# State space: the convolution's last tap formed by ScalarE from PSUM, the accumulator doubled

## The chip, the cores and the metric

The kernel runs on one core of a Trainium2 chip. The metric is the device time of one execution in microseconds, from the runs of the kernel without a profile; lower is better. The profile is of one further execution on the same core.

## The reference, cut to what matters

The reference is one layer of attention, a mixture of experts, a state-space layer and a second mixture of experts, all in float32, over 16 sequences of 512 tokens and 256 features. The change touches only the state-space layer:

```python
u = h @ Win + b_in                      # 256 -> 512 channels
u = u.transpose(0, 2, 1)
u = jax.lax.conv_general_dilated(u, conv_w, window_strides=(1,), padding=[(CONV_D - 1, 0)],
        feature_group_count=D_IN, ...) + conv_b[None, :, None]      # 4 taps per channel
...
def step(hc, u_t):
    hc = jnp.einsum('bdr,drs->bds', hc, A) + u_t[:, :, None] * Bv[None]
    y = jnp.einsum('bds,ds->bd', hc, Cv)
    return (hc, y)
```

For each channel the convolution is a weighted sum of u at the token itself and the three before it, plus a bias. The last tap is that of the token itself. With p for the product h @ Win, the last tap with both biases is `w3 * (p + b_in) + conv_b`, which is also `w3 * p + (w3 * b_in + conv_b)`.

## The kernel before, in words

The layers follow each other as blocks of code, each with its own semaphores. `state_space` is the fourth of six such blocks. Its 512 channels are worked through in QC = 4 chunks of 128 channels (the partitions), in a hardware loop on every engine. The scan over 512 tokens is done as 16 blocks of 32 tokens, with powers of the transition matrices. Within a chunk the work is, in the order of TensorE's instructions:

- For each of the 16 batches b: `project(b)` (line 1553) makes the 128x512 product of the chunk in PSUM bank b % 2 (line 1560), and up to two `square` steps (line 1564) of the matrices follow, 30 in all. Their results go through a ring of six PSUM banks, and `begin` waits until the use six places back has been read. ScalarE reads both: `take(b)` (line 1658) copies the product with the first bias to `upad[:, b % 2]` (line 1662), and `squared` (line 1665) copies the squares to `pw` and `qv` (lines 1677 to 1682).
- O and K (lines 1591 and 1596), two short products.
- R (line 1603): 32 transposes by TensorE of `tbd`, which GpSimd has spread from `qv` (line 1526, recorded as line 1454, the helper's). ScalarE copies them to `rbd` (line 1698).
- S (line 1614): 64 matmuls over `ut`, the transposed convolution of all 16 batches, and `rbd`. They wait for `ut_ready` of the last batch and for ScalarE's last copy of R. ScalarE copies the results (line 1702).
- X (line 1623) in four rounds, each with VectorE's additions (line 1746) and, but for the last, squares; then Y (lines 1639 and 1641), whose results are copied back over `ut` by VectorE (line 1749) and ScalarE (line 1709).

VectorE does the convolution while TensorE projects and squares. For each batch it waits for `u_ready`, forms the last tap with the second bias (line 1721), adds the three other taps one after the other in `acc` (line 1725, a scalar_tensor_tensor), and transposes `acc` in 32x32 blocks to `ut` (line 1730). Each of these five waits for the one before by a semaphore; there is one `acc`. Behind the last batch it turns a table for GpSimd (line 1736). At the end of a chunk it makes 16 output transposes to `yts` (line 1755) before it begins the next chunk's convolution.

GpSimd makes four spreads of 128x2048 per chunk, two of `qv` once the squares of level 4 are read and two of `wo` behind them, and then one of 128x4096.

SyncE loads the rows of batches 0 and 1 of the next chunk, and the chunk's matrices, while X ends; then it stores the 16 outputs, each behind VectorE's transpose of it (line 1505), and only behind these comes the load of batch 2 of the next chunk (line 1481, called in `turn`).

Of the kernel before, what the change touches and what calls it, by code (L numbers as in the profile page):

```python
# [6 lines left out]
P = 128  # L7
# [4 lines left out]
ALU = mybir.AluOpType  # L12
ACT = mybir.ActivationFunctionType
AX = mybir.AxisListType

BATCH, SEQ, D = 16, 512, 256
# [11 lines left out]
CHUNK = 32  # L28
# [4 lines left out]
KW = 4  # L33
GATE, ID, ROW = 2 * D, 2 * D + 1, 2 * D + 4
START = 1
# [1305 lines left out]
def state_space(nc, c, hT_d, win, b_in, conv_w, conv_b, a_bd, at_bd, b_bd, b_col, c_col, yT_d):  # L1341
# [10 lines left out]
    with ExitStack() as ctx:  # L1352
        def sb(name, shape, dt=F32):
            return ctx.enter_context(nc.sbuf_tensor(f"s_{name}", shape, dt))

        def sem(name, software=False):
            s = ctx.enter_context(nc.semaphore(f"s_{name}"))
            primed.append((s, software))
            return s

        win_sb = sb("win", [P, DC, P])
        bias = sb("bias", [P, 2])
        taps = sb("taps", [P, KW])
# [12 lines left out]
        rbd = sb("rbd", [P, CHUNK, P])  # L1376
        hb = sb("hb", [P, 2, DC, SEQ])
        upad = sb("upad", [P, 2, KW - 1 + SEQ])
        acc = sb("acc", [P, SEQ])
        ut = sb("ut", [P, CHUNK, NCH, BATCH])  # L1380
        xs = sb("xs", [P, NPAIR, NCH, BATCH])
        yts = sb("yts", [P, YB, SEQ])
        ps = ctx.enter_context(nc.psum_tensor("s_ps", [P, 8, 512], F32))
# [6 lines left out]
        first_ready = sem("first_ready")  # L1390
        proj_full = sem("proj_full")
        u_ready = sem("u_ready")
        conv_step = sem("conv_step")
        ut_ready = sem("ut_ready")
        ring_full = sem("ring_full")
# [47 lines left out]
        def bank(key):  # L1443
            return 2 + number[key] % 6
# [93 lines left out]
        def _(pe):  # L1538
            pe.wait_ge(zeroed, START + 2)
            with pe.Fori(0, QC) as q:  # L1540
# [12 lines left out]
                def project(b):  # L1553
                    pe.wait_ge(hb_loaded[b % 2], START + 16 * (BATCH // 2) * q + 16 * (b // 2 + 1))
                    if b >= 2:
                        pe.wait_ge(u_ready, START + BATCH * q + b - 1)
                    else:
                        pe.wait_ge(u_ready, START + BATCH * q)
                    for k in range(DC):
                        last = pe.matmul(ps[:, b % 2, :], win_sb[:, k, :], hb[:, b % 2, k, :],  # L1560
                                         start=(k == 0), stop=(k == DC - 1))
                    last.then_inc(proj_full, 1)
# [21 lines left out]
                for b in range(BATCH):  # L1584
                    project(b)
                    for level, g in steps[2 * b:2 * b + 2]:
                        square(level, g)
# [57 lines left out]
        def full(eng, q, key):  # L1645
            eng.wait_ge(ring_full, START + NU * q + number[key] + 1)

        @block.scalar
        def _(act):
            with act.Fori(0, QC) as q:  # L1650
                act.wait_ge(loaded, START + 160 * q + 160)

                act.wait_ge(o_spread, START + q)
                act.activation(pw[:, :, P], cb[:, 0, :], ACT.Copy).then_inc(first_ready, 1)
                act.activation(qv[:, :, CHUNK - 1], cb[:, 1, :], ACT.Copy).then_inc(first_ready, 1)
                act.wait_ge(k_stored, START + 32 * q)

                def take(b):
                    act.wait_ge(proj_full, START + BATCH * q + b + 1)
                    if b >= 2:  # L1660
                        act.wait_ge(ut_ready, START + BATCH * q + b - 1)
                    act.activation(upad[:, b % 2, KW - 1:], ps[:, b % 2, :], ACT.Identity, bias=bias[:, 0:1])\
                       .then_inc(u_ready, 1)

                def squared(level, g):
                    w = 2 ** level if level < 5 else 0
                    a, z = groups[g][0], groups[g][-1] + 1

                    full(act, q, ("Q", level, g) if ("Q", level, g) in number else ("P", level, g))
                    for side in "PQ":  # L1670
                        key = (side, level, g)
                        if key not in number:
                            continue
                        src = ps[:, bank(key), 0:(z - a) * (P + w)].rearrange("p (i n) -> p i n", n=P + w)
                        if side == "P":
                            if w:
                                act.activation(pw[:, a:z, P + w:P + 2 * w], src[:, :, P:], ACT.Copy)
                            last = act.activation(pw[:, a:z, 0:P], src[:, :, 0:P], ACT.Copy)
                        else:
                            if w:  # L1680
                                act.activation(qv[:, a:z, CHUNK - 2 * w:CHUNK - w], src[:, :, 0:w], ACT.Copy)
                            last = act.activation(qv[:, a:z, CHUNK:], src[:, :, w:], ACT.Copy)  # L1682
                        last.then_inc(act_read, 1)

                steps = [(level, g) for level in range(5) for g in range(len(groups))]
                for b in range(BATCH):
                    take(b)
                    for level, g in steps[2 * b:2 * b + 2]:
                        squared(level, g)
                full(act, q, ("O",))  # L1690
                act.activation(wo[:, :, :].rearrange("p i n -> p (i n)"), ps[:, bank(("O",)), :], ACT.Copy)\
                   .then_inc(act_read, 1)
                full(act, q, ("K",))
                act.activation(k_sb[:, :, :].rearrange("p i n -> p (i n)"), ps[0:8, bank(("K",)), :], ACT.Copy)\
                   .then_inc(act_read, 1)
                for n in range(8):
                    full(act, q, ("R", n))
                    act.activation(rbd[:, 4 * n:4 * n + 4, :].rearrange("p i n -> p (i n)"), ps[:, bank(("R", n)), :],
                                   ACT.Copy).then_inc(act_read, 1)
                for n in range(8):  # L1700
                    full(act, q, ("S", n))
                    act.activation(xs[:, 2 * n:2 * n + 2, :, :].rearrange("p i c b -> p (i c b)"),
                                   ps[:, bank(("S", n)), :], ACT.Copy).then_inc(act_read, 1)
                for s in range(3):
                    for g in range(len(groups)):
                        squared(5 + s, g)
                for n in range(1, NPAIR, 2):
                    full(act, q, ("Y", n))
                    act.activation(ut[:, 2 * n:2 * n + 2, :, :].rearrange("p i c b -> p (i c b)"),
                                   ps[:, bank(("Y", n)), :], ACT.Copy).then_inc(act_read, 1)  # L1710

        @block.vector
        def _(dve):
            dve.wait_ge(zeroed, START + 2)
            with dve.Fori(0, QC) as q:
                dve.wait_ge(loaded, START + 160 * q + 160)
                for b in range(BATCH):
                    dve.wait_ge(u_ready, START + BATCH * q + b + 1)
                    dve.wait_ge(ut_ready, START + BATCH * q + b)
                    u = upad[:, b % 2, :]  # L1720
                    dve.tensor_scalar(acc[:, :], u[:, KW - 1:], taps[:, KW - 1:KW], bias[:, 1:2], ALU.mult, ALU.add)\
                       .then_inc(conv_step, 1)
                    for k in range(1, KW):
                        dve.wait_ge(conv_step, START + KW * (BATCH * q + b) + k)
                        dve.scalar_tensor_tensor(out=acc[:, :], in0=u[:, KW - 1 - k:KW - 1 - k + SEQ],  # L1725
                                                 scalar=taps[:, KW - 1 - k:KW - k], in1=acc[:, :],
                                                 op0=ALU.mult, op1=ALU.add).then_inc(conv_step, 1)
                    dve.wait_ge(conv_step, START + KW * (BATCH * q + b) + KW)

                    dve.transpose(ut[:, :, :, b].rearrange("p i c -> p c i"),  # L1730
                                  acc[:, :].rearrange("p (c t) -> p c t", t=CHUNK)).then_inc(ut_ready, 1)

                dve.wait_ge(tc_loaded, START + 16 * GRP * (q + 1))
                dve.wait_ge(t_spread, START + q)
# [442 lines left out]
```

## Time and profile before

| | us |
|---|---|
| median of 3 runs (3412.52 to 3412.7) | 3412.7 |
| the profiled execution, its own time | 3414.67 |
| its span, first to last instruction | 3412.9 |
| TensorE (PE) busy | 2843.8 (83%) |
| VectorE (DVE) busy | 1918.0 (56%) |
| GpSimd (POOL) busy | 1654.0 (48%) |
| ScalarE (ACT) busy | 1480.5 (43%) |
| line 1725, VectorE, 192 tap sums: busy | 183.0 |
| line 1721, VectorE, 64 first taps: busy | 42.9 |
| line 1662, ScalarE, 64 bias activations: busy | 44.1 |

The profile gives each engine's instructions with start and duration, and for idle time the instruction whose semaphore ended it. PEld is TensorE's weight load, which overlaps its matmuls. The mean granted clock of TensorE is 0.92 of its full 2.4 GHz; it has two levels, 0.5 and 1. A line of a row is the line of the kernel; where a helper issues the instruction it is the helper's (1454 for the spreads). Times in rows are from the start of the span.

### The profile page before, as it was taken

Reading aid. Unit: us, or ns where it says so; the run is one execution under the profiler, and the core shown is the slowest. Engines: PE = TensorE matmul, PEld = TensorE weight load, DVE = VectorE, ACT = ScalarE, POOL = GpSimd, SP = SyncE. Lnnn points to the kernel's source line nnn. Section 1 sums busy time; section 2 is a strip of 40 time slices with the busy share of each in tenths; the row PEclk is TensorE's granted clock in tenths of the full one; section 3 lists DMA queues with packets and bytes.
Section 4 is the critical chain, followed back from the end, with each engine's and each line's share of the span. In section 5 each row is a group of like instructions: output and inputs, shape, how many; then the busy total and the mean of one; then the engine's idle time right before and its main releaser. Section 6 shows DMA issues by size and latency. Waiting matters only on the chain. (4 is left out here: it accounts for less than half of the span.)

```text
span 3412.9 us, 55722 instructions
## 1 busy us (share of the span) xinstructions
PE 2843.8 (83%) x20352; PEld 2097.7 (61%) x20352; DVE 1918.0 (56%) x3932; ACT 1480.5 (43%) x2587; POOL 1654.0 (48%) x1814
## 2 busy tenths in 40 slices
PE   1899999999999998499993118988898969869998
PEld 1455555555555555399993116868686858759997
DVE  1267776667776766344444867384756635524443
ACT  0566666565665664045441104243333414325443
POOL 1755656666666661367773430102020204557775
PEclk9999999999999998599996558999999989879999
DMA  8501111111111110345442334240414129745452
GB/s 270 168 20 38 32 32 32 32 32 32 32 32 32 44 39 23 106 138 176 146 153 75 129 111 132 59 136 19 157 26 154 41 95 282 235 150 175 143 167 86
DMA packets 225215, 339.79 MB, mean 100 GB/s; under 512 B 37367, under 2 KB 133753, under 8 KB 223472
## 3 DMA queue, kind: packets, MB, share of 16 engines
q1 hardware_dynamic: 187856, 248.75, 23.7%
q10 hardware_dynamic: 20768, 42.21, 4.0%
q0 software_dynamic: 16384, 45.99, 3.6%
q8 instruction: 140, 2.29, 0.3%
q14 instruction: 67, 0.55, 0.1%
HBM read 206.70 MB, written 134.82 MB: 100 GB/s over the span
## 5 line engine op out<-in xcount | busy, mean ns | idle before, releaser
L383 POOL TENSOR_SCALAR a_e<-a_e 128x512 f32<-128x512 f32 x640 | 411.3, 643 | 114.2 <-ACT a_e L691 64.1
L909 DVE TENSOR_TENSOR a_weight<-a_ps,keep 128x512 int32<-128x512 int32 x640 | 396.9, 684 | 88.0 <-PE a_ps L506 88.0
L691 ACT ACTIVATE a_e<-a_ps 128x512 f32<-128x512 f32 x640 | 330.2, 603 | 258.1 <-PE a_ps L481 257.9
L1115 PE MATMUL e_ps<-e_w_halves,e_hT 128*128 128x256 f32 x3072 | 376.1, 284 | 0.0
L1115 PEld LDWEIGHTS e_ps<-e_w_halves,e_hT 128*128 128x128 f32 x3072 | 370.6, 192 | 0.2
L1100 PE MATMUL e_ps<-e_rowsT,e_w_halves 128*128 128x512 f32 x1536 | 359.3, 393 | 4.2 <-DVE e_rowsT L1148 4.2
L685 ACT ACTIVATE a_weight<-a_weight 128x2048 f32<-128x2048 f32 x160 | 305.3, 1908 | 105.2 <-DVE a_weight L909 105.2
L1135 ACT ACTIVATE e_ps<-e_ps,e_b 128x512 f32<-128x512 f32 x256 | 169.4, 662 | 371.4 <-PE e_ps L1100 358.5
L1100 PEld LDWEIGHTS e_ps<-e_rowsT,e_w_halves 128*128 128x128 f32 x1536 | 289.7, 190 | 64.3 <-issue 5.0
L1454 POOL TENSOR_TENSOR s_tbd<-s_qv,head_of 128x2048 f32<-128x2048 f32 x8 | 30.8, 3874 | 552.4 <-ACT s_qv L1682 552.4
L1154 DVE TENSOR_TENSOR e_hT<-e_ps,e_hT 128x512 fp32r<-128x512 f32 x256 | 177.1, 692 | 213.6 <-ACT e_hT L1137 213.6
L506 PE MATMUL a_ps<-a_q,a_kT 32*128 32x512 f32 (+3 forms) x2048 | 205.0, 462 | 0.0
L481 PE MATMUL a_ps<-a_q,a_kyT 32*128 32x128 f32 (+3 forms) x2048 | 197.4, 460 | 0.0
L1725 DVE SCALAR_TENSOR_TENSOR s_acc<-s_upad,s_taps,s_acc 128x512 f32<-128x512 f32 x192 | 183.0, 953 | 6.8
L1269 PE MATMUL n_ps<-ident,n_h 128*128 128x128 f32 x128 | 31.4, 427 | 186.1 <-DVE n_h L1330 186.1
L493 PE MATMUL a_ps<-a_e,sel 128*32 128x512 f32 (+3 forms) x2048 | 173.6, 446 | 14.6 <-POOL a_e L388 14.6
L1560 PE MATMUL s_ps<-s_hb,s_win 128*128 128x512 f32 x256 | 127.6, 623 | 62.1 <-DMA s_hb<-hT 58.3
L1164 DVE TENSOR_TENSOR e_ps<-e_ps,e_b 128x256 f32<-128x256 f32 x128 | 55.4, 433 | 202.8 <-PE e_ps L1115 202.8
L425 POOL TENSOR_TENSOR a_q<-a_qraw,parity 128x512 f32<-128x512 f32 x64 | 65.2, 1039 | 211.7 <-PE a_ps L506 129.1
L506 PEld LDWEIGHTS a_ps<-a_q,a_kT 32*128 32x128 f32 x2048 | 112.8, 184 | 85.5 <-DVE a_weight L909 55.9
L388 POOL TENSOR_SCALAR_AFFINE_SELECT a_e<-a_e 128x512 f32<-128x512 f32 x256 | 159.4, 641 | 11.8
L1746 DVE TENSOR_TENSOR s_xs<-s_ps,s_xs 128x480 f32<-128x480 f32 (+3 forms) x128 | 72.5, 566 | 157.5 <-PE s_ps L1623 150.4
(235 smaller groups left out, 5781.4 us busy)
## 6 DMA issues: line engine op xcount, KB each, us to landing
e_w<-in_w SPq DMA_DIRECT2D x64, 1024.0 KB, 10.9
rows<-a_blank ACTq DMA_DIRECT2D x2, 16512.0 KB, 93.3
e_rows<-rows SPq DMA_DIRECT2D x32, 1032.0 KB, 5.1
s_hb<-hT SPq DMA_DIRECT2D x64, 512.0 KB, 4.1
yT<-s_yts SPq DMA_DIRECT2D x64, 256.0 KB, 2.0
o_yT<-yT SPq DMA_DIRECT2D x16, 1024.0 KB, 7.3
a_x<-in_x SPq DMA_DIRECT2D x16, 512.0 KB, 4.7
a_xres<-in_x SPq DMA_DIRECT2D x16, 512.0 KB, 4.2
```

Source lines behind the costliest of these rows:

```text
L383: pool.tensor_scalar(unit, unit, HIGH, LOW, ALU.min, ALU.max).then_inc(clip_step, 1)
L481: last = pe.matmul(out[:, at:at + SEQ - t * P], kyT[strip, k, t * P:(t + 1) * P], q[strip, n % 2, k, e, t * P:SEQ], start=True, stop=True)
L493: last = pe.matmul(ps[rows_of(r), AG_BANK, t * P:SEQ], sel[:, 2 * k + e, :], e_ring[:, G % E_RING, r, at:at + SEQ - t * P], start=(g == 0) ...
L506: last = pe.matmul(out[:, at:at + SEQ - t * P], kT[strip, n % 2, k, t * P:(t + 1) * P], q[strip, n % 2, k, e, t * P:SEQ], start=True, stop ...
L685: act.activation(w, w, ACT.Ln, scale=0.25, bias=1.0).then_inc(ln_done, 1)
L691: act.activation(e_ring[:, G % E_RING, r, :], ps[:, unit_no["E", n, g, r] % BANKS, :], ACT.Exp, scale=0.25).then_inc(exp_done, 1)
L909: dve.tensor_tensor(w_ring[:, G % W_RING, r, :].bitcast(I32), ps[:, unit_no["W", n, g, r] % BANKS, :].bitcast(I32), keep[:, KEEP[g % 5], : ...
L1100: last = pe.matmul(ps[:, 2 + j % 4, :], w1_halves[:, u, a, k, j * P:(j + 1) * P], rowsT[:, u, b, k, :], start=((a, b, k) == terms[0]), sto ...
L1115: last = pe.matmul(ps[:, 6 + t % 2, 0:D], hT[:, a, j, t * P:(t + 1) * P], w2_halves[:, b, j, :], start=((a, b, j) == terms[0]), stop=((a, ...
L1135: act.activation(bank, bank, ACT.Relu, bias=b1_sb[:, u, j:j + 1]).then_inc(h_ready, 1)
L1154: dve.tensor_tensor(hT[:, 1, j, :], ps[:, 2 + j % 4, :], hT[:, 0, j, :], ALU.subtract)\
L1725: dve.scalar_tensor_tensor(out=acc[:, :], in0=u[:, KW - 1 - k:KW - 1 - k + SEQ], scalar=taps[:, KW - 1 - k:KW - k], in1=acc[:, :], op0=ALU ...
```

## The change

ScalarE gets a second activation per batch. It reads the same PSUM bank as the first and writes `w3 * p + offset` to `acc[:, b % 2]`, with `scale` and `bias` both read per partition from memory. `offset`, 128x1, is `w3 * b_in + conv_b`, made by VectorE once per chunk, behind the output transposes of the chunk before it in VectorE's order. ScalarE waits for it at batch 0 of each chunk, between its two activations. VectorE no longer forms the last tap; its first tap sum waits for both activations. `acc` has two halves. TensorE's `project` now waits for the second activation (`acc_ready`) before it writes a bank again.

```diff
-        acc = sb("acc", [P, SEQ])
+        acc = sb("acc", [P, 2, SEQ])
+        offset = sb("offset", [P, 1])
...
+        offset_ready = sem("offset_ready")
+        acc_ready = sem("acc_ready")
...
                     if b >= 2:
-                        pe.wait_ge(u_ready, START + BATCH * q + b - 1)
+                        pe.wait_ge(acc_ready, START + BATCH * q + b - 1)
                     else:
-                        pe.wait_ge(u_ready, START + BATCH * q)
+                        pe.wait_ge(acc_ready, START + BATCH * q)
...
                     act.activation(upad[:, b % 2, KW - 1:], ps[:, b % 2, :], ACT.Identity, bias=bias[:, 0:1])\
                        .then_inc(u_ready, 1)
+                    if b == 0:
+                        act.wait_ge(offset_ready, START + q + 1)
+                    act.activation(acc[:, b % 2, :], ps[:, b % 2, :], ACT.Identity, bias=offset[:, 0:1],
+                                   scale=taps[:, KW - 1:KW]).then_inc(acc_ready, 1)
...
                 dve.wait_ge(loaded, START + 160 * q + 160)
+
+                dve.scalar_tensor_tensor(out=offset[:, :], in0=taps[:, KW - 1:KW], scalar=bias[:, 0:1], in1=bias[:, 1:2],
+                                         op0=ALU.mult, op1=ALU.add).then_inc(offset_ready, 1)
                 for b in range(BATCH):
+                    dve.wait_ge(acc_ready, START + BATCH * q + b + 1)
                     dve.wait_ge(u_ready, START + BATCH * q + b + 1)
-                    dve.wait_ge(ut_ready, START + BATCH * q + b)
-                    u = upad[:, b % 2, :]
-                    dve.tensor_scalar(acc[:, :], u[:, KW - 1:], taps[:, KW - 1:KW], bias[:, 1:2], ALU.mult, ALU.add)\
-                       .then_inc(conv_step, 1)
+                    u, sums = upad[:, b % 2, :], acc[:, b % 2, :]
                     for k in range(1, KW):
-                        dve.wait_ge(conv_step, START + KW * (BATCH * q + b) + k)
-                        dve.scalar_tensor_tensor(out=acc[:, :], in0=u[:, KW - 1 - k:KW - 1 - k + SEQ],
-                                                 scalar=taps[:, KW - 1 - k:KW - k], in1=acc[:, :],
+                        if k > 1:
+                            dve.wait_ge(conv_step, START + (KW - 1) * (BATCH * q + b) + k - 1)
+                        dve.scalar_tensor_tensor(out=sums, in0=u[:, KW - 1 - k:KW - 1 - k + SEQ],
+                                                 scalar=taps[:, KW - 1 - k:KW - k], in1=sums,
                                                  op0=ALU.mult, op1=ALU.add).then_inc(conv_step, 1)
-                    dve.wait_ge(conv_step, START + KW * (BATCH * q + b) + KW)
+                    dve.wait_ge(conv_step, START + (KW - 1) * (BATCH * q + b + 1))
 
                     dve.transpose(ut[:, :, :, b].rearrange("p i c -> p c i"),
-                                  acc[:, :].rearrange("p (c t) -> p c t", t=CHUNK)).then_inc(ut_ready, 1)
+                                  sums.rearrange("p (c t) -> p c t", t=CHUNK)).then_inc(ut_ready, 1)
```

## Rows read from the trace of the kernel before

**Rows 1.** Busy time by stretch: stretch, us; each engine's busy us (instructions); clock; DMA

```profile
2058.00:2795.00 737.00, 641.90 (x3840) 549.90 (x3840) 453.90 (x556) 266.53 (x776) 90.99 (x21) 0.93 0.28 85
```

**Rows 2.** The same for the instructions of S (line 1614), sum of the four chunks

```profile
sum 735.00, PE 63.72 PEld 53.58; mean PE 15.93 PEld 13.40
```

**Rows 3.** Groups by form: busy us, mean ns | idle us before, what ended it

```profile
L1662 ACT ACTIVATE s_upad<-s_ps,s_bias 128x512 f32<-128x512 f32 x64 | 44.1, 688 | 91.4 <-PE s_ps L1560 78.0 <-DVE s_ut L1730 13.4
...
L1614 PE MATMUL s_ps<-s_ut,s_rbd 128*128 128x256 f32 x256 | 63.7, 415 | 15.6 <-DVE s_ut L1730 15.6
...
L1279 ACT ACTIVATE n_hT<-n_ps,n_nw 128x512 f32<-128x512 f32 x32 | 20.3, 684 | 208.8 <-PE n_ps L1269 208.8
...
L1702 ACT ACTIVATE s_xs<-s_ps 128x512 f32<-128x512 f32 x32 | 19.1, 597 | 59.7 <-PE s_ps L1614 59.7
```

**Rows 4.** Order in time, TensorE: start us, us, what [idle before, releaser]; chunks 1, 3

```profile
2315.66 6.00 PE L1603 MATMUL s_ps<-ident,s_tbd 128*128 128x128 f32 x32 [2.80 <-POOL s_tbd L1454]
2325.39 16.65 PE L1614 MATMUL s_ps<-s_ut,s_rbd 128*128 128x256 f32 x64 [3.73 <-DVE s_ut L1730]
...
2356.42 6.32 PE L1623 MATMUL s_ps<-s_xs,s_pw 128*128 128x224 f32 x32 [0.76 <-ACT s_pw L1678]
...
2678.82 5.34 PE L1603 MATMUL s_ps<-ident,s_tbd 128*128 128x128 f32 x32 [2.37 <-POOL s_tbd L1454]
```

**Rows 5.** Order in time, VectorE, end of the convolutions of chunk 1

```profile
2306.01 2.33 DVE L1725 SCALAR_TENSOR_TENSOR s_acc<-s_upad,s_taps,s_acc 128x512 f32<-128x512 f32 x3
2308.37 1.07 DVE L1730 STREAM_TRANSPOSE s_ut<-s_acc 128x512 f32<-128x512 f32 x1
2309.55 2.52 DVE L1721 TENSOR_SCALAR s_acc<-s_upad,s_taps,s_bias 128x512 f32<-128x512 f32 x1
2312.11 11.98 DVE L1725 SCALAR_TENSOR_TENSOR s_acc<-s_upad,s_taps,s_acc 128x512 f32<-128x512 f32 x3
2324.13 1.04 DVE L1730 STREAM_TRANSPOSE s_ut<-s_acc 128x512 f32<-128x512 f32 x1
```

**Rows 6.** Order in time, GpSimd, the same place

```profile
2307.82 7.71 POOL L1454 TENSOR_TENSOR s_tbd<-s_qv,head_of 128x2048 f32<-128x2048 f32 x2 [156.46 <-ACT s_qv L1682]
2315.49 8.05 POOL L1454 TENSOR_TENSOR s_obd<-s_wo,head_of 128x2048 f32<-128x2048 f32 x2
```

**Rows 7.** Order in time, ScalarE, the same place

```profile
2304.70 0.69 ACT L1662 ACTIVATE s_upad<-s_ps,s_bias 128x512 f32<-128x512 f32 x1 [0.64 <-PE s_ps L1560]
2306.17 0.21 ACT L1677 ACTIVATE s_pw<-s_ps 128x48 f32<-128x48 f32 x1 [0.78 <-PE s_ps L1579]
...
2308.38 0.69 ACT L1662 ACTIVATE s_upad<-s_ps,s_bias 128x512 f32<-128x512 f32 x1 [0.63 <-PE s_ps L1560]
...
2320.22 2.17 ACT L1698 ACTIVATE s_rbd<-s_ps 128x512 f32<-128x512 f32 x4 [0.25 <-PE s_ps L1603]
...
2333.44 0.60 ACT L1702 ACTIVATE s_xs<-s_ps 128x512 f32<-128x512 f32 x1 [1.13 <-PE s_ps L1614]
```

**Rows 8.** Busy time by stretch, TensorE: stretch, us, busy us (matmuls), granted clock, DMA

```profile
2249.00:2255.00 6.00, 5.08 (x12) 0.50 0.24 88
...
2322.00:2323.00 1.00, 0.00 (x0) 1.00 0.00 0
...
2326.00:2327.00 1.00, 1.00 (x4) 0.50 0.06 16
...
2354.00:2358.00 4.00, 3.24 (x23) 1.00 0.00 0
```

**Rows 9.** Order in time, the turn from chunk 0 to chunk 1, three engines

```profile
2231.84 0.69 ACT L1662 ACTIVATE s_upad<-s_ps,s_bias 128x512 f32<-128x512 f32 x1 [2.43 <-PE s_ps L1560]
...
2245.27 0.55 DVE L1721 TENSOR_SCALAR s_acc<-s_upad,s_taps,s_bias 128x512 f32<-128x512 f32 x1 [0.71 <-DVE s_yts L1755]
...
2249.91 3.78 PE L1560 MATMUL s_ps<-s_hb,s_win 128*128 128x512 f32 x4 [11.04 <-DMA s_hb<-hT]
2253.49 1.50 PE L1579 MATMUL s_ps<-s_pw,s_qv 128*128 128x129 f32 x6
```

## The prediction

> **What bounds the kernel now.** The chain of waits reaches back only through the last 400 us, far behind the stage that is changed, so it says nothing here. I read the stage by the busy time of each engine per stretch first, then by the order in time of each engine at the two places where TensorE stands: the end of the convolutions and the turn from one channel chunk to the next. The state space runs from 2058 to 2795 us; TensorE is busy for 642 of these 737 us, VectorE for 454, ScalarE for 267 [rows 1]. So TensorE bounds it, and VectorE costs time only where TensorE waits for it. That is one place per chunk: ahead of the products S (line 1614) it stands 15.6 us in all, 3.73 us in chunk 1, for the transposed convolution of the last batch [rows 3, 4]. There VectorE's three tap sums take 11.98 us in place of the 2.33 of the batch before, and the first tap takes 2.52 us [rows 5] in place of the usual 0.55 [rows 9]. The cause stands beside them: GpSimd runs four spreads of 128x2048 back to back from 2307.82 to 2323.54, about 3.9 us each [rows 6], and VectorE's four operations end 0.3 to 0.6 us after each spread ends (2312.07, 2324.09, two between). Each VectorE operation gets one turn between two spreads. The transpose at 2308.37 took 1.07 us although a spread had been issued at 2307.82, so a transpose needs no turn [rows 5, 6].
>
> **The ordinary batches: nothing.** Removed are 64 first taps on VectorE, 0.58 us start to start. Added are 64 activations of 128x512 on ScalarE with two pointer operands. No row has both; a copy with none takes 597 ns, one with a bias pointer 688, one with a scale pointer 684 [rows 3]. I add 91 and 87 to 597: about 0.78 us (bounds 0.69 and 0.9). The Trainium skill, page "ScalarE: Activation LUTs", section "What ACT_TABLE_LOAD costs", has each pointer operand add about 93 ns, which the rows bear out (91 and 87), and by its line the new one takes about 0.8 us, an estimate from that page; the sum would not move by 0.1 us a chunk.
> The bias activation of batch 14 starts at 2304.70, and ScalarE next has something to read at 2306.17, 1.47 us later [rows 7]. The new one starts some 0.6 us behind the first and is followed by the next after about 0.68, 1.28 in all: it fits into ScalarE's wait for TensorE, with 0.1 to 0.2 us to spare. If that cover were gone, only the excess, once per chunk, would reach the end of the squares. VectorE now starts its first remaining tap when the new activation ends, at 2304.70 + 1.39 = 2306.09, where it started it at 2306.01. The first tap has moved from one place of a serial chain to another: outside VectorE's short backlogs, a batch is finished no earlier, since project and squares set the pace at about 4.4 us a batch. The 43 us that VectorE loses of its busy time are worth nothing by themselves. The double accumulator removes no wait that a row shows. The new wait of TensorE (the bank must be read twice) looks back two batches, some 9 us, and holds nothing.
>
> **The end of the convolutions: the gain.** In batch 15 VectorE has three operations that need a turn, where it had four. In chunk 1: the first tap sum can start at 2308.38 + 1.39 = 2309.77, well ahead of the first spread's end at about 2311.8, and ends about 2312.4. It holds the second spread 0.28 us longer than the old first tap did (0.55 in place of 0.27 us behind the spread). The second ends at 2316.4, the third at 2320.4, one spread earlier than 2324.09, the transpose at 2321.5. TensorE then no longer waits for it but for ScalarE's copies of the transposed matrices, which end at 2322.39 [rows 7]. They will come 0.37 us later than before: 0.28 by the spread, 0.09 by batch 14's later end, as the first spread waits for that. So S starts at 2322.39 + 0.37 + 0.1 of signalling = 2322.86, where it started at 2325.39: 2.5 us. For all four chunks: 15.6 us of waiting [rows 3], less the gap that is left between those transposes on TensorE (end 2321.66) and the last copy, 0.83 us with signalling, times 4, less 4 x 0.37: 15.6 - 3.4 - 1.5 = 10.7 us.
>
> On those turns there is a rule of the Trainium skill, page "SBUF — State Buffer", section "Who interferes with whom": a VectorE instruction with two SBUF inputs contends with a GpSimd one that reads SBUF, one with at most one input and outside the two-port modes does not, and whoever starts first holds the ports for the whole instruction. By it the old first tap (one input) would need a turn only in a two-port mode; had it needed none, removing it would save no turn. The row decides: 2.52 us, so it took one. With the transpose the trace agrees (1.07 us).
>
> **The clock in S.** While TensorE waits ahead of S the granted clock falls from 1.00 to 0.50 (2.4 to 1.2 GHz), and stays there after S has begun [rows 8]. At the full clock S delivers a bank every 1.73 us (the 0.60 of a copy and the 1.13 of idle time ahead of it, at 2333.44 [rows 7]), so eight take 13.8 us and, with its tail, S is busy 14.0. It is busy 63.7 us over four chunks [rows 2], 7.8 more than 4 x 14.0. Would the clock still fall over the 0.8 us gap that is left? Gaps of 0.76 us lie further down the same chunk (2356.42 is one), and there the clock stays at 1.00 [rows 4, 8]; and it was still 1.00 at 2322 to 2323, where S will start. I take the whole 7.8 us, and zero as the other bound.
>
> **The turn of a chunk: hidden.** The combined bias is now made by VectorE (128x1, some 0.1 us), after the 16 output transposes of the chunk before; VectorE is free for a chunk's first operation at 2245.27. ScalarE comes to the activation that waits for it behind the one at 2231.84 [rows 9], so it stands some 13 us, and behind it are queued the copies of the first four squares, batch 1's two activations, and thereby TensorE: its fourth square needs a bank that the first left, so it waits from about 2237.5 (this square's 1.4 us ahead of 2238.9, where it stopped before). From 2245.4: activation 0.6, copies of the first square 0.9 to 1.4, then the fourth square, 1.3 us from side to side at the low clock, where six matmuls show 1.50 [rows 9], done by about 2249.4. TensorE stood the 11.04 us ahead of 2249.91 for the load of batch 2 anyway, which is queued on SyncE behind the last output store, and that behind the same transposes. So the stall costs 0, with 0.5 us to spare; if the cover fails, TensorE loses up to the 2.6 us of that square, three times. Chunk 0 has the bias at once. GpSimd's last spread, which only the products Y behind all of X read, and SyncE's loads for the next chunk move along with TensorE.
>
> **The sum.** 10.7 + 7.8 = 18.5 us less. The profiled execution took 3414.67 us, 1.8 more than its span of 3412.95, and the median of the runs is 3412.7. I take the difference from the median: 3394.2. The clock's steps fall elsewhere against the work once earlier chunks are shorter: the transposes ahead of S took 6.00 us in chunk 1 and 5.34 in chunk 3 for that alone [rows 4], which over four chunks and three turns leaves some 4 us of either sign.
>
> **The rivals.**
> 1. *The clock falls in S all the same.* For it: the transposes ahead of S took 6.00 us in one chunk and 5.34 in another, so part of them ran at the low clock, and TensorE comes to S with little work at the full one behind it. Against it: the rows at the 0.76 us gap. Then only the waiting goes: 3412.7 - 10.7 = 3402.0.
> 2. *The turn gains too.* The fourth square now runs just ahead of batch 2's project, where TensorE had stood 11 us; between 2249 and 2255 it was busy 5.08 us at 0.50 [rows 8]. If this wakes the clock, up to half of that is saved, 2.5 us x 3 = 7.6: 3386.6. Against: that square is short.
> 3. *The turn is not saved.* The last transpose, now issued while the fourth spread runs, waits for it: it would end at 2325.0 and S start at 2325.2, as before, and only a wait is renamed; about 0.2 us x 4, 3411.9. Against it is the 1.07 us transpose beside a spread.
> 4. *Slower: ScalarE's stall comes out from under the load.* At a turn ScalarE has 5.3 us of postponed work (two activations' pairs and four squares' copies) and TensorE 2.6 us. If this is paid in series after batch 2 has landed, it costs 7.9 us three times, 23.7, and the kernel is 23.7 - 18.5 = 5.2 slower: 3417.9. It decides from 6.2 us of lateness per turn; by the rows there are 0.5 us of slack.
>
> **How the numbers follow.** The forecast (3390 to 3399 alone) has 0.58, rival 1 0.18, rival 2 0.13, rival 3 0.07, rival 4 0.04. The range of 3387 to 3403 takes in the forecast, rival 1 and most of rival 2, about 0.86. About 0.2%, 6.8 us, is what can be told from no change. Faster by more: forecast and rivals 1 and 2, 0.89; within it: rival 3, 0.07; slower: 0.04.
>
> **What would show it.** After the change, VectorE's last batch should show three tap sums of about 3 to 4 us and its transpose over some 3 us ahead of the end of GpSimd's fourth spread; the wait ahead of S should be about 0.8 us, ended by ScalarE's copies (line 1698 of before), and S busy near 14 us with a clock of 1.00. A wait for the transpose there, or a transpose over 3 us long, speaks for rival 3; S near 16 us for rival 1. At a turn ScalarE should stand 13 us for VectorE and TensorE still start batch 2 some 4.6 us after VectorE's first operation; later than that is rival 4. The forecast is wrong if the copies come later than 0.4 us, or if a low clock only moves into another product.

## The result, and the profile after

The changed kernel takes 3392.61 us (median of 4 runs, 3388.97 to 3395.53) where the kernel before takes 3412.7: 20.1 us less, a ratio of 0.9936 with a 95% interval of 0.9924 to 0.9949. The forecast was 3394.2. Measured twice more beside the experiments it was 3387.8 and 3390.59, against 3412.15 and 3408.1 of before on the same chips, ratios 0.9931 (0.9918 to 0.9944) and 0.9940 (0.9926 to 0.9954). The ratios, here and below, are taken over the runs and not from the two medians, from which they differ by up to 0.1%.

The head of the page, with the busy time of each engine, after:

```profile
span 3393.8 us, 55668 instructions
## 1 busy us (share of the span) xinstructions
PE 2844.8 (84%) x20352; PEld 2098.2 (62%) x20352; DVE 1870.6 (55%) x3872; ACT 1521.3 (45%) x2651; POOL 1656.5 (49%) x1814
```

VectorE has lost 47 us of busy time and ScalarE has gained 41, and neither number is the gain. The groups by form of the state space, after (they answer to [rows 3]):

```profile
L1734 DVE SCALAR_TENSOR_TENSOR s_acc<-s_upad,s_taps,s_acc 128x512 f32<-128x512 f32 x192 | 177.5, 924 | 56.2 <-ACT s_acc L1669 50.5
...
L1617 PE MATMUL s_ps<-s_ut,s_rbd 128*128 128x256 f32 x256 | 56.3, 381 | 3.6 <-ACT s_rbd L1705 3.6
L1669 ACT ACTIVATE s_acc<-s_ps,s_offset,s_taps 128x512 f32<-128x512 f32 x64 | 49.7, 776 | 38.1 <-DVE s_offset L1725 38.1
```

VectorE's tap sums now wait 50.5 us for ScalarE: in an ordinary batch the tap has only moved to another place of the chain. The products S (line 1614, now 1617) waited 15.6 us for VectorE; they wait 3.6 now, and for ScalarE's copies of R. They are busy 56.3 us in place of 63.7. The new activation takes 776 ns, and ScalarE stands 38.1 us for the combined bias.

The end of the convolutions of chunk 1, after: TensorE, then VectorE, then GpSimd, in order of time (for [rows 4 to 6]):

```profile
2307.67 1.72 PE L1599 MATMUL s_ps<-s_pw,s_bb 128*8 128x32 f32 x32
2311.93 5.05 PE L1606 MATMUL s_ps<-ident,s_tbd 128*128 128x128 f32 x32 [2.53 <-POOL s_tbd L1457]
2317.95 14.08 PE L1617 MATMUL s_ps<-s_ut,s_rbd 128*128 128x256 f32 x64 [0.97 <-ACT s_rbd L1705]
2331.86 6.64 PE L1626 MATMUL s_ps<-s_xs,s_pw 128*128 128x240 f32 x32
```

```profile
2302.00 2.33 DVE L1734 SCALAR_TENSOR_TENSOR s_acc<-s_upad,s_taps,s_acc 128x512 f32<-128x512 f32 x3 [1.23 <-ACT s_acc L1669]
2304.36 1.09 DVE L1739 STREAM_TRANSPOSE s_ut<-s_acc 128x512 f32<-128x512 f32 x1
2305.68 10.66 DVE L1734 SCALAR_TENSOR_TENSOR s_acc<-s_upad,s_taps,s_acc 128x512 f32<-128x512 f32 x3 [0.22 <-ACT s_acc L1669]
2316.38 1.09 DVE L1739 STREAM_TRANSPOSE s_ut<-s_acc 128x512 f32<-128x512 f32 x1
```

```profile
2303.73 8.06 POOL L1457 TENSOR_TENSOR s_tbd<-s_qv,head_of 128x2048 f32<-128x2048 f32 x2 [153.04 <-ACT s_qv L1689]
2311.76 8.05 POOL L1457 TENSOR_TENSOR s_obd<-s_wo,head_of 128x2048 f32<-128x2048 f32 x2
```

The three tap sums of batch 15 end at 2316.34, while the fourth spread still runs to 2319.81, and the transpose takes 1.09 us beside it. TensorE ends R at 2316.98 and starts S 0.97 us later. The clock, by stretch, after (the columns are those of [rows 8]):

```profile
2318.00:2319.00 1.00, 1.00 (x5) 1.00 0.07 16
2322.00:2326.00 4.00, 4.00 (x20) 1.00 0.00 0
```

ScalarE at the end of the squares, after:

```profile
2300.61 0.69 ACT L1665 ACTIVATE s_upad<-s_ps,s_bias 128x512 f32<-128x512 f32 x1 [0.64 <-PE s_ps L1563]
2301.20 0.77 ACT L1669 ACTIVATE s_acc<-s_ps,s_offset,s_taps 128x512 f32<-128x512 f32 x1
2302.08 0.21 ACT L1684 ACTIVATE s_pw<-s_ps 128x48 f32<-128x48 f32 x1
```

From the bias activation to the next copy are 1.47 us, as before: the second activation fits in.

**The stage segment by segment.** From TensorE's order in time I took, for each chunk, the first matmul of batch 0, of O, of R, of S and of X, and the end of R and of Y. The columns are sums of the four chunks in us, and S is counted up to the first matmul of X, so it is a little less than its busy time. "Whole" is from the first matmul of chunk 0 to the end of Y of chunk 3. It also holds X and Y, 279.5 us in every kernel, and the three waits for the next chunk's first copies, 3.8 to 4.1 us together.

| kernel | batch 0 to O | O to end of R | wait ahead of S | S | whole |
|---|---|---|---|---|---|
| before | 299.6 | 53.2 | 15.6 | 63.1 | 714.7 |
| the change | 296.2 | 54.2 | 3.6 | 55.6 | 692.8 |
| e1_last_batch_only | 300.6 | 54.3 | 3.5 | 55.6 | 697.6 |
| e2_all_but_last | 292.6 | 55.6 | 13.9 | 67.0 | 712.7 |
| e8_last_tap_from_psum | 301.4 | 55.0 | 3.5 | 55.7 | 698.9 |
| e3_extra_tensor_scalar | 295.4 | 55.5 | 13.2 | 63.3 | 710.6 |
| e4_three_extra_transposes | 295.3 | 55.5 | 5.5 | 55.7 | 695.2 |
| e9_seven_extra_transposes | 293.4 | 56.2 | 14.1 | 66.8 | 713.7 |
| e5_before_half_spreads | 300.4 | 56.3 | 3.8 | 55.7 | 699.5 |
| e6_offset_on_scalar | 300.6 | 54.3 | 3.6 | 55.6 | 697.4 |
| e10_last_two_in_psum | 294.7 | 48.1 | 3.9 | 55.7 | 685.6 |

The stage is 21.9 us shorter after the change: 12.1 of waiting ahead of S, 7.4 of S, 3.4 between batch 0 and O, less 1.0 between O and the end of R. The span is 19.1 shorter, as 2.8 us were lost outside the stage: chunk 0 began 1.2 us later and what follows the stage took 1.6 us more. The changed kernel's other two profiles have 692.7 and 692.9 for the stage, while its begin lies at 2054.0, 2060.5 and 2060.7 us. So the stage repeats within 0.2 us, and what lies ahead of it, with the same code, varies by more than 6: below I set the stages side by side and take the kernel's times as a second witness.

### The profile page after: what moved, and what is told of

Read it like the earlier page. It is cut to its first block and busy times, and to the rows that moved or that the text cites. A ratio compares the mean times of both kernels' runs of the same rounds, so it can differ in the third digit from the quotient of the medians.

```text
span 3393.8 us, 55668 instructions
## 1 busy us (share of the span) xinstructions
PE 2844.8 (84%) x20352; PEld 2098.2 (62%) x20352; DVE 1870.6 (55%) x3872; ACT 1521.3 (45%) x2651; POOL 1656.5 (49%) x1814
## 5 line engine op out<-in xcount | busy, mean ns | idle before, releaser
L1734 DVE SCALAR_TENSOR_TENSOR s_acc<-s_upad,s_taps,s_acc 128x512 f32<-128x512 f32 x192 | 177.5, 924 | 56.2 <-ACT s_acc L1669 50.5
L481 PE MATMUL a_ps<-a_q,a_kyT 32*128 32x512 f32 (+3 forms) x2048 | 198.1, 462 | 0.0
L1582 PEld LDWEIGHTS s_ps<-s_pw,s_qv 128*128 128x128 f32 x1024 | 137.5, 194 | 57.2 <-ACT s_pw L1685 27.5
L1582 PE MATMUL s_ps<-s_pw,s_qv 128*128 128x128 f32 (+5 forms) x1024 | 147.5, 281 | 26.9 <-ACT s_pw L1685 26.9
## 6 DMA issues: line engine op xcount, KB each, us to landing
e_w<-in_w SPq DMA_DIRECT2D x64, 1024.0 KB, 10.7
```

Of the source, the lines that this page charges most:

```text
L481: last = pe.matmul(out[:, at:at + SEQ - t * P], kyT[strip, k, t * P:(t + 1) * P], q[strip, n % 2, k, e, t * P:SEQ], start=True, stop=True)
L1582: last = pe.matmul(ps[:, bk, n * (P + w):(n + 1) * (P + w)], stay, move, start=True, stop=True)
L1734: dve.scalar_tensor_tensor(out=sums, in0=u[:, KW - 1 - k:KW - 1 - k + SEQ], scalar=taps[:, KW - 1 - k:KW - k], in1=sums, op0=ALU.mult, op1 ...
```

## The experiments

Two theories stood against each other. **Turns**: beside GpSimd's spreads each VectorE operation of a certain kind (the first tap and the tap sums, but not the transpose) waits for a spread to end, and the change pays because the last batch has three of these and not four. **Relief**: the change pays because VectorE has 64 operations less.

**Who has to lose the tap?** In e1 ScalarE forms the last tap in batch 15 alone, in e2 in all others. Both are the changed kernel with a condition per batch. The diff is shortened, here and in what follows; the waits and semaphore counts that go with it are left out:

```diff
+        on_act = [b == BATCH - 1 for b in range(BATCH)]        # e1;  b < BATCH - 1 in e2
...
+                    if on_act[b]:
+                        act.activation(acc[:, b % 2, :], ps[:, b % 2, :], ACT.Identity, bias=offset[:, 0:1], ...)
...
+                    if not on_act[b]:
+                        dve.tensor_scalar(sums, u[:, KW - 1:], taps[:, KW - 1:KW], bias[:, 1:2], ALU.mult, ALU.add)
```

> ScalarE forms the last tap for batch 15 alone; batches 0 to 14 are as before. Theory (turns): only batch 15's first tap needs a turn beside GpSimd's spreads, so the end of the convolutions gains as in the full change, 10.7 us of waiting and 7.4 of clock in S; ScalarE does not stand at the turn of a chunk, so the 3.4 us found there stay out: 3394 to 3396. Wait ahead of S about 0.9 us, S busy about 14 us. Rival (relief): the gain comes from VectorE's 43 us less work, so a sixteenth of it is left: 3411 to 3412.

> ScalarE forms the last tap for batches 0 to 14; in batch 15 VectorE does it. Theory (turns): four operations again need a turn, the wait ahead of S is 3 to 4.5 us and S is busy about 16 us; only the 3 us or so of the turn of the chunks are left: 3408 to 3413. Rival (relief): 15/16 of the gain is left, 3394.

Beside a kernel before of 3412.15 us, e1 took 3399.15 (ratio 0.9954, 0.9942 to 0.9967) and e2 3410.3 (0.9995, 0.9987 to 1.0004). Four of the 64 taps bring 17.1 us of the stage, the other 60 bring 2.0. Relief falls. The 2.0 of e2 is itself a net sum: 7.0 us less between batch 0 and O and 1.7 less waiting ahead of S, against 2.4 more from O to the end of R, 3.9 more in S and 0.3 more in the waits for the next chunk's first copies. The cleanest figure for ordinary batches is e1 beside e6 (below): neither stalls ScalarE at a turn, one moves 4 taps and the other 64, and their stages are 697.6 and 697.4 us. e2's VectorE in the last batch of chunk 2 has the very rows of before:

```profile
2486.86 2.51 DVE L1743 TENSOR_SCALAR s_acc<-s_upad,s_taps,s_bias 128x512 f32<-128x512 f32 x1
2489.41 11.98 DVE L1749 SCALAR_TENSOR_TENSOR s_acc<-s_upad,s_taps,s_acc 128x512 f32<-128x512 f32 x3
2501.42 1.03 DVE L1754 STREAM_TRANSPOSE s_ut<-s_acc 128x512 f32<-128x512 f32 x1
```

e1 took 3 to 5 us more than was expected. In the stage it gained 17.1 of the expected 18.1 us (10.7 and 7.4). The medians show 13.0, so about 4 us of the miss lie outside the stage, and their cause is open.

**Is it the operation, or its turn?** In e8 nothing leaves VectorE. It is the kernel before, with batch 15's first tap formed by VectorE from PSUM, and with the combined bias made by VectorE once per chunk:

```diff
-                    dve.tensor_scalar(acc[:, :], u[:, KW - 1:], taps[:, KW - 1:KW], bias[:, 1:2], ALU.mult, ALU.add)
+                    if b < BATCH - 1:
+                        dve.tensor_scalar(acc[:, :], u[:, KW - 1:], taps[:, KW - 1:KW], bias[:, 1:2], ALU.mult, ALU.add)
+                    else:
+                        dve.tensor_scalar(acc[:, :], ps[:, b % 2, :], taps[:, KW - 1:KW], offset[:, 0:1], ALU.mult, ALU.add)
```

> The kernel before, with the first tap of batch 15 still on VectorE but read from PSUM with the combined bias, so that it has no input in SBUF. Theory (turns): an operation that reads PSUM needs no turn (about 0.7 us beside a running spread), so three turns are left: 3394 to 3397, although VectorE does as many operations as before. Rival (number of operations, or VectorE's work): it waits for a spread like the old one, 2.5 us, nothing changes: 3412.

It took 3393.89 us (0.9949, 0.9935 to 0.9964), and the stage 698.9. VectorE in chunk 2 of e8, while the first spread runs from 2477.41 to 2481.38:

```profile
2479.22 0.81 DVE L1730 TENSOR_SCALAR s_acc<-s_ps,s_taps,s_offset 128x512 f32<-128x512 f32 x1 [0.20 <-DVE s_ut L1739]
2480.06 9.87 DVE L1734 SCALAR_TENSOR_TENSOR s_acc<-s_upad,s_taps,s_acc 128x512 f32<-128x512 f32 x3
```

The same operation takes 0.81 us from PSUM where it took 2.52 from SBUF [rows 5]. This alone, with no work for ScalarE, brings 15.8 us of the stage, nearly the 17.1 of e1. e8 also keeps the single `acc`, so this gain does not need the doubled accumulator.

**A turn given back, and time without a turn.** e3, e4 and e9 are the changed kernel with something more ahead of batch 15's transpose, written to tiles that nobody reads:

```diff
+                    if b == BATCH - 1:
+                        dve.tensor_scalar(idle[:, 0, :], u[:, KW - 1:], taps[:, KW - 1:KW], bias[:, 1:2], ALU.mult, ALU.add)   # e3
...
+                        for j in range(3):                                                       # e4;  7 in e9
+                            dve.transpose(idle[:, j, :].rearrange("p (c t) -> p c t", t=CHUNK),
+                                          u[:, KW - 1:].rearrange("p (c t) -> p c t", t=CHUNK))
```

> The changed kernel with one operation more on VectorE in batch 15, a tensor_scalar of 128x512 from SBUF to a scratch tile nobody reads, ahead of the transpose. Theory (turns): it waits for the fourth spread, so the wait ahead of S is 3 us and more again and S runs partly at the low clock: 14 to 18 us over the change, 3407 to 3411. Rival (time of the operation): 0.55 us more, four times, mostly inside the slack of 0.3 us: 3393 to 3395.

> The changed kernel with three more transposes of 128x512 from SBUF to scratch tiles ahead of batch 15's own: some 3.2 us of VectorE time that needs no turn. If transposes need no turn, each takes 1.05 us, the wait ahead of S grows from 0.9 to about 3.8 us with slack taken off, 11.5 us over four chunks, and if the length of the wait is what lowers the clock, S is busy about 16 us again, 7 more: 3409 to 3412. If the clock did not depend on that wait: 3404. If transposes needed turns, one would wait for the fourth spread: waits over 4 us, 3413 and more.

> The changed kernel with seven more transposes of 128x512 to scratch tiles ahead of batch 15's own. Three of them took 1.88 us, so seven take some 4.4 us and no turn beside GpSimd; the wait ahead of S is about 15.4 us over four chunks, as before the change, with nothing else of the old order restored. If the length of TensorE's wait is what lowers the clock in S, S takes 15.4 to 16.7 us per chunk again and the kernel is 17 to 21 us over the change. If the clock was low in S for another reason (the spreads, or what ran ahead of it), S stays at 13.9 and it is 12 us over the change.

e3 took 3412.29 us against 3414.99 before (0.9993, 0.9981 to 1.0005), 1.3 us above the range that was expected: one operation of 0.55 us per chunk gives back 17.8 of the stage's 21.9 us. Its row in chunk 2, and GpSimd's last two spreads, which end at 2505.28:

```profile
2501.75 3.82 DVE L1739 TENSOR_SCALAR s_idle<-s_upad,s_taps,s_bias 128x512 f32<-128x512 f32 x1
...
2497.23 8.05 POOL L1458 TENSOR_TENSOR s_obd<-s_wo,head_of 128x2048 f32<-128x2048 f32 x2
```

e4 missed its number: 3394.5 us (0.9943, 0.9928 to 0.9957) in place of 3409 and more. Its transposes cost 0.6 us each, not the 1.05 of those to `ut`, so the wait ahead of S grew only to 5.5 us. They write contiguous rows where the others scatter; that this makes the difference is likely and was not tried by itself. VectorE, GpSimd and TensorE in its chunk 2, the chunk with the longest wait, and the clock in S (columns as in [rows 8]):

```profile
2491.62 1.88 DVE L1740 STREAM_TRANSPOSE s_idle<-s_upad 128x512 f32<-128x512 f32 x3
2493.43 1.02 DVE L1744 STREAM_TRANSPOSE s_ut<-s_acc 128x512 f32<-128x512 f32 x1
...
2487.11 8.05 POOL L1458 TENSOR_TENSOR s_obd<-s_wo,head_of 128x2048 f32<-128x2048 f32 x2
...
2494.68 14.08 PE L1618 MATMUL s_ps<-s_ut,s_rbd 128*128 128x256 f32 x64 [2.28 <-DVE s_ut L1744]
...
2497.00:2500.00 3.00, 3.00 (x16) 1.00 0.00 0
```

It shows two things all the same. Four transposes ran beside the fourth spread, which ends at 2495.16, without waiting. And S kept the full clock, 14.08 us, behind a wait of 2.28 us. e9 has the wait of the old kernel again, made of transposes alone; VectorE, TensorE and the clock in its chunk 1:

```profile
2315.96 4.25 DVE L1740 STREAM_TRANSPOSE s_idle<-s_upad 128x512 f32<-128x512 f32 x7
...
2321.35 16.86 PE L1618 MATMUL s_ps<-s_ut,s_rbd 128*128 128x256 f32 x64 [3.53 <-DVE s_ut L1744]
...
2318.00:2319.00 1.00, 0.00 (x0) 1.00 0.00 0
2322.00:2324.00 2.00, 2.00 (x6) 0.50 0.04 8
```

It took 3407.6 us, 17.0 over the change beside it and level with before (0.9999, 0.9990 to 1.0008); S takes 66.8 us in all, even more than the 63.1 of before. With nothing of the old order but the wait's length, the low clock in S is back. In all thirteen profiles S took 13.9 us to the start of X behind the waits of 0.81 to 2.28 us, and 15.4 to 16.8 behind those of 2.67 to 4.39.

**More turns in place of fewer operations.** e5 is the kernel before with GpSimd's four spreads cut in half, and nothing taken off VectorE:

```diff
                 for j in range(2):
-                    last = spread(pool, tbd[:, j::2, :], qv[:, :, 0:CHUNK], head_of[:, GRP * j:GRP * (j + 1)])
+                    for h in range(0, NPAIR, NPAIR // 2):
+                        last = spread(pool, tbd[:, j + 2 * h:j + 2 * h + NPAIR - 1:2, :],
+                                      qv[:, h:h + NPAIR // 2, 0:CHUNK], head_of[:, GRP * j:GRP * (j + 1)])
...                                                                # the same for obd and wo
```

> The kernel before, with each of GpSimd's four spreads of 128x2048 cut into two of 128x1024 and nothing moved off VectorE. Theory (turns): VectorE gets a turn every 1.8 to 2.3 us in place of 4, so its four operations end after about 8 us and the transpose some 4 us earlier; S starts when ScalarE has copied R: 3394 to 3398, a little over the change for eight starts of spreads. Rival (VectorE needs less work): 3412 or, with GpSimd slower by its starts, more.

It took 3400.82 us against 3414.99 (0.9962, 0.9950 to 0.9974), 3 us above the range that was expected; the stage is 15.2 us shorter than before. VectorE and GpSimd, chunk 2 of e5:

```profile
2486.75 0.80 DVE L1725 TENSOR_SCALAR s_acc<-s_upad,s_taps,s_bias 128x512 f32<-128x512 f32 x1
2487.59 6.86 DVE L1729 SCALAR_TENSOR_TENSOR s_acc<-s_upad,s_taps,s_acc 128x512 f32<-128x512 f32 x3
2494.48 1.09 DVE L1734 STREAM_TRANSPOSE s_ut<-s_acc 128x512 f32<-128x512 f32 x1
```

```profile
2485.00 8.90 POOL L1454 TENSOR_TENSOR s_tbd<-s_qv,head_of 128x1024 f32<-128x1024 f32 x4 [154.20 <-ACT s_qv L1686]
2493.86 7.89 POOL L1454 TENSOR_TENSOR s_obd<-s_wo,head_of 128x1024 f32<-128x1024 f32 x4
```

The turns come after 2 us in place of 4, the three tap sums take 6.86 us in place of 11.98, and the wait ahead of S is that of the change. The price is on the other side: the tap sums take their turns inside the first two spreads, and R begins 1.2 us later in each chunk.

**The turn of a chunk.** In e6 ScalarE makes the combined bias itself, at the head of the chunk, and stands for nobody:

```diff
+                act.activation(offset[:, :], taps[:, KW - 1:KW], ACT.Identity, bias=bias[:, 1:2],
+                               scale=bias[:, 0:1]).then_inc(offset_ready, 1)
...
-                dve.scalar_tensor_tensor(out=offset[:, :], in0=taps[:, KW - 1:KW], scalar=bias[:, 0:1], in1=bias[:, 1:2], ...)
```

> The changed kernel with the combined bias made by ScalarE at the head of the chunk, so that ScalarE never stands for VectorE at the turn. Theory: the stall was hidden and moved the fourth square to just ahead of batch 2's project, which woke the clock; without it the 3.4 us found at the turns go, 3394 to 3397. Rival (the stall costs time): it gets faster than the change, 3388 to 3391.

It took 3396.46 us against 3414.99, 0.9949 (0.9936 to 0.9961), and the stage is 4.6 us longer than the change's, all but 0.2 of it between batch 0 and O. TensorE at the turn from chunk 0 to 1, first in the changed kernel, then in e6:

```profile
2244.06 1.66 PE L1582 MATMUL s_ps<-s_pw,s_qv 128*128 128x129 f32 x6 [8.99 <-ACT s_pw L1685]
2245.51 1.50 PE L1582 MATMUL s_ps<-s_qv,s_pw 128*128 128x129 f32 x6
2247.32 3.23 PE L1563 MATMUL s_ps<-s_hb,s_win 128*128 128x512 f32 x4 [0.31 <-DMA s_hb<-hT]
2250.39 0.83 PE L1582 MATMUL s_ps<-s_pw,s_qv 128*128 128x129 f32 x6
...
2252.17 1.88 PE L1563 MATMUL s_ps<-s_hb,s_win 128*128 128x512 f32 x4
```

```profile
2244.51 3.78 PE L1563 MATMUL s_ps<-s_hb,s_win 128*128 128x512 f32 x4 [11.18 <-DMA s_hb<-hT]
2248.08 1.50 PE L1582 MATMUL s_ps<-s_pw,s_qv 128*128 128x129 f32 x6
...
2250.68 1.88 PE L1563 MATMUL s_ps<-s_hb,s_win 128*128 128x512 f32 x4
```

From the end of the third square to batch 2's product, the fourth square included, are 12.3 us in the changed kernel and 12.5 in e6. The difference comes behind it: from the start of batch 2's product to that of batch 3's are 4.85 us in the changed kernel and 6.17 in e6. In the changed kernel the fourth square lies behind the long part of the halt, at the low clock, and the clock rises while batch 2 is projected. In e6 the whole product and the first half of the square behind it run low. Clock by stretch, before and then after, batch 2 starting at 2249.91 and at 2247.32:

```profile
2252.00:2255.00 3.00, 3.00 (x10) 0.50 0.00 0
```

```profile
2249.00:2252.00 3.00, 3.00 (x18) 0.85 0.07 5
```

The six kernels with the late square need 292.6 to 296.2 us from batch 0 to O, the five without it 299.6 to 301.4. At the turns batch 2's product takes 1.98 to 3.40 us with the late square and 3.46 to 3.78 without it. So the gain is of no fixed size: 4.4 us for the change against e6, and 8.0 for e2 against e1. The stall of ScalarE, which looks like a cost of 38 us in the groups, is a small gain; that it acts through the clock is read from these rows and was not tried by itself.

**Further than the change.** If the wait is for a second SBUF operand, a sum kept in PSUM has none:

```diff
-                    act.activation(acc[:, b % 2, :], ps[:, b % 2, :], ACT.Identity, bias=offset[:, 0:1],
+                    sums = ps[:, b % 2, :] if b >= BATCH - 2 else acc[:, b % 2, :]
+                    act.activation(sums, ps[:, b % 2, :], ACT.Identity, bias=offset[:, 0:1],
...
-                    u, sums = upad[:, b % 2, :], acc[:, b % 2, :]
+                    u, sums = upad[:, b % 2, :], ps[:, b % 2, :] if b >= BATCH - 2 else acc[:, b % 2, :]
```

> The changed kernel again, as the measure for the two other runs on this chip: 17 to 24 us less than before.

> The changed kernel with the sums of batches 14 and 15 kept in their PSUM banks in place of the SBUF accumulator: ScalarE writes its activation there, and VectorE's tap sums read one operand from SBUF and one from PSUM and write PSUM. As many operations on every engine as in the change. Theory (a VectorE operation needs a turn when it has two operands in SBUF, or a fast form of one): none of the tap sums waits, GpSimd's spreads take 3.5 us each in place of 4.0, and R starts 0.6 to 1.1 us earlier per chunk: the kernel is 2 to 5 us under the change, and batch 15 is done within 4 us. Rival (any tap sum contends with a spread): the tap sums still take 3 to 4 us each, and the time is that of the change within 1 us.

e10 took 3379.95 us, where the change took 3390.59 and the kernel before 3408.1 beside it: a ratio of 0.9918 to before (0.9902 to 0.9934). VectorE and GpSimd, chunk 1 of e10:

```profile
2297.15 2.34 DVE L1735 SCALAR_TENSOR_TENSOR s_ps<-s_upad,s_taps,s_ps 128x512 f32<-128x512 f32 x3 [0.22 <-ACT s_ps L1670]
2299.52 1.07 DVE L1740 STREAM_TRANSPOSE s_ut<-s_ps 128x512 f32<-128x512 f32 x1
```

```profile
2295.22 7.16 POOL L1457 TENSOR_TENSOR s_tbd<-s_qv,head_of 128x2048 f32<-128x2048 f32 x2 [150.17 <-ACT s_qv L1690]
2302.34 7.16 POOL L1457 TENSOR_TENSOR s_obd<-s_wo,head_of 128x2048 f32<-128x2048 f32 x2
```

Three tap sums take 2.34 us beside the spreads, no more than the 2.33 of batch 14 in [rows 5]; the spreads take 3.6 us each in place of 4.0, and R starts 0.9 us earlier in each chunk. The stage is 7.3 us under the change's, more than the 2 to 5 I had expected: 3.6 from the start of R, 2.5 because R then runs 5.1 us in all four chunks (6.4 in two of them in the change), the rest between batch 0 and O. The medians differ by 10.6 us; the 3.3 beyond the stage are not explained by the change and may be luck.

The changed kernel's other run, which served e1, e2 and e8 as a measure:

> The changed kernel once more, as the measure for the other runs on this chip. Both theories: 20 us less than before, 3392.6 within 3.

It came out at 3387.8 us, 24.4 under before and 4.8 under the number expected, with a stage of 692.7 us: the difference lies outside the stage.

## Why the prediction came out, step by step

- **Ordinary batches at nothing.** Held: with the stall at the turn left out of both, 64 taps moved (e6) and 4 taps moved (e1) give the same stage within 0.2 us. The new activation, put together from three rows as 0.78 us, took 0.776. By the figures of the Trainium skill, page "ScalarE: Activation LUTs", section "What ACT_TABLE_LOAD costs", the estimate was 0.8 us, and the trace agrees.
- **The wait ahead of S.** Forecast 15.6 less 3.4 of remaining gap; 3.6 remain. R was to come 4 x 0.37 = 1.5 us later; from O to the start of R it is 31.3 in place of 29.9, 1.4. In chunk 1 that is the first two spreads, which take 8.06 us in place of 7.71. The sum of the two was 10.7, and 10.7 were measured (12.1 less 1.4).
- **The clock in S.** Forecast 7.8, measured 7.4: S at the full clock is busy 14.08 us and not 14.0, and 63.72 less 4 x 14.0 is 7.7, so 0.1 was a slip. That a gap of 0.8 to 1.0 us would keep the clock was argued from gaps further down; the changed kernel shows it, with S at 1.00 behind 0.97 us, and e9 shows that the longer wait alone brings the low clock back.
- **The turn of a chunk at 0.** This step failed: the forecast had no gain here. The stall stayed hidden as worked out (the fourth square was done at 2247.0, 0.3 us ahead of batch 2's rows), but its effect on the clock was given to rival 2 and left out of the sum. Measured against before it is 3.4 us, against e6, the same kernel without the stall, 4.4, for which the forecast had nothing. Rival 2 had the mechanism and a price of 7.6, up to all that the low clock cost there; in the changed kernel batch 2's own projection still runs mostly low.
- **The sum.** 18.5 was forecast; the stage gained 21.9, of which the execution kept 19.1 and the medians 20.1. (The profiled execution took 1.7 us more than its span and not 1.8; the sum does not use it.) That the median came within 1.6 us of the forecast is partly luck: 3.4 us that were left out and 2.8 lost outside the stage offset each other.
- **Rival 3, the turn not saved,** falls with the transposes of 0.6 and 1.09 us beside a running spread. Batch 15's transpose ended 2.3 us ahead of the fourth spread's end; the forecast wrote some 3 us, and its own times give 2.4. Rival 1 falls with S at 1.00, and rival 4 with TensorE's wait of 0.3 us for batch 2.
- **The rule of the Trainium skill** on the ports that VectorE shares with GpSimd ("SBUF — State Buffer", section "Who interferes with whom"), quoted ahead of the result: an instruction with two SBUF inputs contends, one with a single input outside the two-port modes does not. The runs agree for the tap sums, 10.66 us for three with both operands in SBUF and 2.34 with one in PSUM (e10), for the tap read from PSUM, 0.81 us (e8), and for the transpose, to which nothing was added. The tap from SBUF has a single input and did wait (2.52 us, and 3.82 in e3). By the rule it then runs in a two-port mode. No run shows the mode itself, but two figures fit: from SBUF this tap takes 0.55 us alone and from PSUM 0.81, while in e10 a tap sum takes 0.75 us with both operands in SBUF and 0.76 with one in PSUM.

## What to carry to other kernels

Look for the last few operations of an engine before another engine's wait ends, and count those that contend with a neighbour: one fewer of them per chunk was worth 17 us here, the 60 others next to nothing. Keeping the sums of the last two batches in PSUM removed the contention in e10. A wait of TensorE can cost more than its length: behind the 3.5 us waits of e9 S also took 2.8 us longer per chunk, at the low clock, so a wait should be priced together with the busy time of what follows it. A stall that sits under a load can be free, and can even help by moving work next to the end of the halt.

## What the runs showed of the hardware that was not expected

A tensor_scalar of 128x512 from SBUF takes 0.55 us alone, 2.52 and 3.82 where a GpSimd tensor_tensor of 128x2048 was under way, and 0.81 beside one if it reads PSUM. GpSimd loses too: its spreads take 3.6 us with no such operation of VectorE between them (e10) and about 4.0 with one. A transpose of 128x512 in 32x32 blocks takes 0.6 us to contiguous rows and 1.05 to the scattered places of `ut`. S ran at the full clock behind waits of up to 2.28 us (e4) and began at the low one behind those of 3.53 (e9) and 3.73 us (before).
